# Layer norm of a pre-norm attention and expert layer: its two halves in two successive pairs, statistics by aggregation

## The edit

- Pairs 2 and 10 keep the statistics (VectorE) and the power (GpSimd). The shift, the four scaled copies and the turning go to pairs 3 and 11, at positions 0, 3 and 23; the high and low parts to the start of pairs 4 and 12.
- The routing that hangs on the second of these norms moves by a pair: logits in pair 12, gates in 13, their turning in 14, their parts in 15. TensorE's waits move accordingly; the one for the low part of the gates now stands ahead of the first use in the tail.
- The join of the two half statistics of each token block, by seven narrow operations over 128 x 4 in three dependent parts, becomes four `bn_aggr` (one per block) and one addition of epsilon. This holds for all four norms.

```diff
--- before.py
+++ after.py
@@ -29,9 +29,9 @@
 PE_AT = dict(proj_k=2, proj_q=8, proj_v=10, turn_max=18, turn_o=17, prep=23, wo=23)
 
 MAX_AT = {0: (1, 2), 2: (1, 3), 5: (2, 0), 7: (2, 1)}
-ACT_AT = dict(gate_row=0, hi_k=1, w_hi=0, hi_q=6, v_hi=8, o_hi=12, rexp=1, ln=11, ln_hi=0)
+ACT_AT = dict(gate_row=0, hi_k=1, w_hi=0, hi_q=6, v_hi=8, o_hi=12, rexp=1, ln=3, ln_hi=0)
 DVE_AT = dict(acc=0, rden0=4, lo_k=2, norm0=7, lo_q=8, v=10, rden1=9, norm1=9, row=13, o_lo=13, gates0=2,
-              gates1=3, gates2=4, gates3=10, gates4=11, x1=0, stats0=1, stats1=2, stats2=6, stats3=7, ln=10,
+              gates1=3, gates2=4, gates3=10, gates4=11, x1=0, stats0=1, stats1=2, stats2=6, ln=0,
               ln_lo=0, diff=0, bias=0, gate_lo=2)
 
 PE_FIRST = dict(turn_first=1, proj_k=2, proj_q=6, proj_v=10, turn_max=18)
@@ -409,13 +409,13 @@
                         weights_hi(EARLY + x)
                     if at == place["o_hi"] and x > 0:
                         o_hi(x - 1)
-                    if x % PAIRS == 2 and at == place["ln"]:
-                        ln_norm(1 + x // PAIRS, y_tok[:, 1, :, :] if x == 2 else xw)
-                    if x % PAIRS == 3 and at == place["ln_hi"]:
+                    if x % PAIRS == 3 and at == place["ln"]:
+                        ln_norm(1 + x // PAIRS, y_tok[:, 1, :, :] if x == 3 else xw)
+                    if x % PAIRS == 4 and at == place["ln_hi"]:
                         xT_hi(1 + x // PAIRS)
-                    if x == PAIRS + 4 and at == place["rexp"]:
+                    if x == PAIRS + 5 and at == place["rexp"]:
                         route_exp(0)
-                    if x == PAIRS + 6 and at == place["gate_row"]:
+                    if x == PAIRS + 7 and at == place["gate_row"]:
                         gate_hi(0)
 
             def gelu(k):
@@ -448,9 +448,7 @@
 
             def ln_stats(n, src, part):
                 if part > 0:
-                    dve.wait_ge(S["ln_chain"], n * 3 + part)
-                me, qe, mo, qo = (stats[:, :, f] for f in (1, 2, 4, 5))
-                mean, var, tmp = ln[:, 0, :], ln[:, 1, :], ln[:, 3, :]
+                    dve.wait_ge(S["ln_chain"], n * 2 + part)
                 if part == 0:
                     if n == B:
                         dve.wait_ge(S["x1_ok"], 1)
@@ -459,17 +457,12 @@
                 if part == 1:
                     if n > 0:
                         dve.wait_ge(S["xn_ok"], n)
-                    nc.vector.tensor_tensor(mean, me, mo, ALU.add)
-                    nc.vector.tensor_tensor(tmp, me, mo, ALU.subtract)
-                    ins = nc.vector.tensor_tensor(var, qe, qo, ALU.add)
-                if part == 2:
-                    nc.vector.tensor_scalar(mean, mean, 0.5, None, ALU.mult)
-                    nc.vector.tensor_scalar(var, var, 1.0 / D, EPS, ALU.mult, ALU.add)
-                    ins = nc.vector.scalar_tensor_tensor(out=tmp, in0=tmp, scalar=0.25, in1=tmp, op0=ALU.mult, op1=ALU.mult)
-                if part < 3:
+                    for t in range(NB):
+                        ins = nc.vector.bn_aggr(ln[:, 0:2, t], stats[:, t, :])
+                if part < 2:
                     ins.then_inc(S["ln_chain"], 1)
                 else:
-                    nc.vector.tensor_tensor(var, var, tmp, ALU.add).then_inc(S["var_ok"], 1)
+                    nc.vector.tensor_scalar(ln[:, 1, :], ln[:, 1, :], EPS, None, ALU.add).then_inc(S["var_ok"], 1)
 
             def ln_shift(n):
                 dve.wait_ge(S["rstd_ok"], n + 1)
@@ -591,7 +584,7 @@
             nc.vector.memset(warm[:, :], 0.0).then_inc(S["warm_ok"], 1)
             nc.vector.memset(stack[DH:DH + 1, 0:1, KB0:KB1 + 1, :], 1.0).then_inc(S["ones_ok"], 1)
             dve.wait_ge(y_in[0], 16)
-            for part in range(4):
+            for part in range(3):
                 ln_stats(0, y_tok[:, 0, :, :], part)
             ln_shift(0)
             weights_lo(0)
@@ -654,20 +647,20 @@
                         src = y_tok[:, 1, :, :] if n == 1 else xw
                         if n == 1 and at == place["stats0"]:
                             dve.wait_ge(y_in[1], 16)
-                        for part in range(4):
+                        for part in range(3):
                             if at == place[f"stats{part}"]:
                                 ln_stats(n, src, part)
-                        if at == place["ln"]:
-                            ln_shift(n)
-                    if x % PAIRS == 3 and at == place["ln_lo"]:
+                    if x % PAIRS == 3 and at == place["ln"]:
+                        ln_shift(1 + x // PAIRS)
+                    if x % PAIRS == 4 and at == place["ln_lo"]:
                         ln_lo(1 + x // PAIRS)
-                    if x == PAIRS + 4 and at == place["diff"]:
+                    if x == PAIRS + 5 and at == place["diff"]:
                         route_diff(0)
-                    if x == PAIRS + 4:
+                    if x == PAIRS + 5:
                         for part in range(5):
                             if at == place[f"gates{part}"]:
                                 route_gates(0, part)
-                    if x == PAIRS + 6 and at == place["gate_lo"]:
+                    if x == PAIRS + 7 and at == place["gate_lo"]:
                         gate_lo(0)
                     if x == X - 1 and at % 2 == 1 and s in DVE_P_LO:
                         dve.wait_ge(S["exp_ok"], x * 8 + s + 1)
@@ -954,8 +947,8 @@
                         project(x + 2, 1)
                     if at == place["proj_v"] and g + 1 < VG:
 
-                        if x % PAIRS == 3:
-                            pe.wait_ge(S["xT_lo_ok"], 2 + x // PAIRS)
+                        if x == 4:
+                            pe.wait_ge(S["xT_lo_ok"], 2)
                         if x == BIAS_PAIR + 1:
                             pe.wait_ge(S["b_out_ok"], 1)
                         if x == PAIRS + 2:
@@ -969,9 +962,9 @@
                         if g + 1 < VG:
                             pe.wait_ge(S["vlo_ok"], (g + 1) * NB + x % 4 + 1)
                         if x == PAIRS + 4:
+                            pe.wait_ge(S["xT_lo_ok"], 3)
+                        if x == PAIRS + 5:
                             pe.wait_ge(S["diff_ok"], 1)
-                        if x == PAIRS + 6:
-                            pe.wait_ge(S["gTl_ok"], 1)
                         turn_maxima(x + 1)
                     if at == place["turn_o"] and x > 0:
                         pe.wait_ge(S["o_ok"], 2 * x)
@@ -980,13 +973,13 @@
                         else:
                             pe.wait_ge(S["acc_ok"], x - 1)
                         turn_o()
-                    if at == place["prep"] and x in (2, PAIRS + 1, PAIRS + 2, PAIRS + 3, PAIRS + 5):
+                    if at == place["prep"] and x in (3, PAIRS + 1, PAIRS + 3, PAIRS + 4, PAIRS + 6):
                         pe.wait_ge(S["mrow_ok"], x + 1)
-                        if x % PAIRS == 2:
+                        if x % PAIRS == 3:
                             turn_ln(1 + x // PAIRS)
                         elif x == PAIRS + 1:
                             turn_x1(0)
-                        elif x == PAIRS + 3:
+                        elif x == PAIRS + 4:
                             route(0)
                         else:
                             turn_gates(0)
@@ -1032,6 +1025,7 @@
             up(1)
             out_proj(LAST)
             up(2)
+            pe.wait_ge(S["gTl_ok"], 1)
             spread_gates(1)
             spread_gates(2)
             for k in range(K_ALL):
```

## The program it belongs to

```python
# y: 16 x 512 x 128; 16 heads of 64; D = 128
x = L0_attn_y
x = x + attn(layernorm(x), Wq, bq, Wk, bk, Wv, bv, Wo, bo)   # softmax over 512 keys
x = x + ffn(layernorm(x), shared_up, shared_down, routed_up, routed_down, router_w)

def layernorm(x, eps=1e-5):
    m = mean(x, axis=-1); v = var(x, axis=-1)
    return (x - m) / sqrt(v + eps)
# ffn: 2 shared experts and 16 routed ones of width 64, exact GELU; gates are the
# four largest of softmax(x @ router_w.T), not normalised again
```

## Where the time went without the edit

| what | value |
|---|---|
| median of 3 runs | 265.26 us (264.22 to 266.32) |
| profiled execution, its own time | 262.77 us |
| span of its slowest core (4) | 260.3 us; the cores 255.1 to 260.3 us |
| mean granted TensorE clock, core 4; all cores | 0.971; 0.971 to 0.991 |
| PE busy | 228.7 us (88%) |
| DVE busy | 198.3 us (76%) |
| POOL busy | 171.9 us (66%) |
| ACT busy | 148.1 us (57%) |

### One profiled run, no edit

How to read it: one execution, slowest core, us unless ns; L and a number is a source line. 1 busy time by engine, 2 the same in 40 slices (tenths; PEclk the granted TensorE clock), 3 DMA queues, 4 the chain that set the end, 5 groups by cost and what they waited for, 6 DMA issues and landing times.

```text
span 260.3 us, 6132 instructions; the slowest of 8 cores (255.1 to 260.3 us)
## 1 busy us (share of the span) xinstructions
PE 228.7 (88%) x2370; PEld 120.6 (46%) x2414; DVE 198.3 (76%) x370; ACT 148.1 (57%) x253; POOL 171.9 (66%) x172
## 2 busy tenths in 40 slices
PE   8586778997799999999999998799999998879693
PEld 2122243554355556555555645455555675324330
DVE  4386683798677878878888889888987737678795
ACT  2542553763675757676575754775656675238330
POOL 1505383877368778887879987476767993475472
PEclk9797997999799999999999999999999999999998
DMA  6225556443133425343241424051523000000011
GB/s 136 69 61 108 142 127 192 100 97 71 42 73 95 102 62 122 83 86 86 56 84 41 93 45 105 8 107 24 115 55 73 3 0 4 0 3 0 0 40 40
DMA packets 19195, 17.88 MB, mean 69 GB/s; under 512 B 3424, under 2 KB 17376, under 8 KB 19168
## 3 DMA queue, kind: packets, MB, share of 16 engines
q1 hardware_dynamic: 18880, 17.48, 29.6%
q10 hardware_dynamic: 288, 0.02, 0.1%
HBM read 4.35 MB, written 0.52 MB: 19 GB/s over the span
## 4 chain that ended last, share of the span: by engine, by line
PE 57%; DVE 15%; SPq 9%; ACT 5%; issue 5%; DMA 3%; POOL 3%; another core or an unknown queue 0%; DVEq 0%; ACTq 0%
PE ps_s L915 9%; SPq L218 9%; PE ps_s L909 6%; PE ps_z L784 5%; PE ps_o L808 5%; PE ps_o L809 5%; PE ps_o L810 4%; PE ps_m L745 4%; PE ps_m L744 4%; PE ps_m L748 3%; DVE a L692 3%; PE ps_m L816 2%; ACT xn L362 2%; DMA stack<-mrow 2%; DVE mx L545 2%
## 5 line engine op out<-in xcount | busy, mean ns | idle before, releaser
L301 POOL TENSOR_TENSOR p_lo<-p 128x512 bf16<-128x512 f32 x126 | 129.0, 1041 | 50.4 <-ACT p L393 50.3
L393 ACT ACTIVATE p<-ps_s 128x512 f32<-128x512 f32 x128 | 76.1, 596 | 43.3 <-PE ps_s L915 40.6
L535 DVE TENSOR_REDUCE mx<-ps_z 128x2 f32<-128x1024 f32 x60 | 73.3, 1222 | 19.7 <-PE ps_z L784 19.5
L808 PE MATMUL ps_o<-vt,p 128*128 128x65 bf16 x512 | 60.5, 194 | 1.9 <-DVE o_sb L561 1.9
L809 PE MATMUL ps_o<-vt,p 128*128 128x64 bf16 x512 | 60.5, 196 | 0.0
L810 PE MATMUL ps_o<-vt,p_lo 128*128 128x65 bf16 x512 | 60.1, 194 | 0.0
L808 PEld LDWEIGHTS ps_o<-vt,p 128*128 128x128 bf16 x512 | 48.8, 98 | 17.2 <-DVE o_sb L561 3.8
L809 PEld LDWEIGHTS ps_o<-vt,p 128*128 128x128 bf16 x512 | 48.3, 98 | 12.6 <-issue 0.7
L915 PE MATMUL ps_s<-stack 65*128 65x512 bf16 x128 | 49.6, 387 | 3.7 <-DMA stack<-mrow 2.2
L810 PEld LDWEIGHTS ps_o<-vt,p_lo 128*128 128x128 bf16 x512 | 48.3, 100 | 0.0
L909 PE MATMUL ps_s<-stack 128*128 128x512 bf16 x101 | 39.0, 386 | 0.0
(11 more groups left out here) (158 smaller groups left out, 356.7 us busy)
## 6 DMA issues: line engine op xcount, KB each, us to landing
stack<-h_stage SPq DMA_DIRECT2D x32, 128.0 KB, 2.4
stack<-l_stage SPq DMA_DIRECT2D x64, 64.0 KB, 2.0
stack<-h_stage SPq DMA_DIRECT2D x64, 64.0 KB, 2.0
w<-w SPq DMA_DIRECT2D x12, 256.0 KB, 3.3
y_tok<-y SPq DMA_DIRECT2D x2, 256.0 KB, 3.9
x1T<-yT SPq DMA_DIRECT2D x1, 512.0 KB, 3.8
outT<-o_st SPq DMA_DIRECT2D x4, 128.0 KB, 1.8
stack<-mrow SPq DMA_DIRECT2D x15, 2.0 KB
```

The lines of the kernel that those rows point to most:

```text
L301: nc.gpsimd.tensor_tensor(p_lo[:, h, kc, :], p32[:, h, kc, :], p_hi(h, kc), ALU.subtract).then_inc(S["plo_ok"], 1)
L393: act.activation(p32[:, h, kc, :], ps_s[:, s % 2, :], ACT.Exp, scale=SCALE).then_inc(S["exp_ok"], 1)
L535: nc.vector.tensor_reduce(mx[:, x % 2, :, t], ps_z[:, :, :], AX.X, ALU.max).then_inc(S["max_ok"], 1)
L808: mm(d, ph, vh, start=(kc == 0 and t == 0), stop=False, skip_group_check=True)
```

## Measured

Change in run time: -3.9%.

The changed kernel takes 255.21 us (median; the kernel before, on the same chip, 264.84 us): ratio 0.9614, 95% interval 0.9544 to 0.9684. The profiled execution took 255.91 us; its cores span 249.7 to 253.8 us.

A forecast was written before the change was run, and what follows sets the result against it. TensorE was taken as the limit in the attention loop but not around the two inner norms; two thirds of 5.7 us, 3.8, less 0.6 gives 3.2 us, plus a little clock: 265.3 - 3.5 = 261.8 us, range 258.8 to 265.2.

The forecast's parts named there:

- The cause named: In one pair VectorE waits 1.23 us for the root, shift delays the row maximum, ScalarE waits 2.46 us before normalising.
- The stake: Around the two inner layer norms, at most about 5.7 us: extra idle 3.0 and 1.4 us, clock 1.3 us.
- Two thirds of it recovered: Of the 5.7 us around the two inner norms, 3.8 us recovered, less 0.6 us: 3.2 us.
- The aggregation counted as nothing: In the norms' join, four aggregations and one addition replacing seven narrow operations were counted as no gain.
- The price in pairs 3 and 11, 0.3 us each: ScalarE's four normalisations, 1.65 us between second and third exponential of the next pair, idle TensorE 0.3 us each.
- The feared way to the other side: In the next pair normalisation starves the third exponential, shift the first maximum: about 268 us; chance of over 1% slower 0.07.
- Moving the routing by a pair, counted as nothing: Routing behind the second inner norm moves one pair later, counted as no cost.
- The clock: After the first pause a granted clock of 0.74 over 65.00:71.50, worth another 1.3 us.

## Review

### Why the prediction was wrong: the right pause, priced too low, and a join that was not free

The prediction was 261.8 us (258.8 to 265.2), a gain of 3.5 us; the kernel took 255.21 us, 9.6 us less than before. In what follows a pair is one of the 16 stages of the main loop, with eight exponentials on ScalarE; its length runs from its first exponential to that of the next pair and is the median over the eight cores of one profiled execution.

**The main cause of the measured gain.** Half a chain of a layer norm no longer has to finish in the pair in which it begins. Before, the root stood in GpSimd's in-order queue behind the low part of the fifth probability block, in pair 2 also behind one of weights. From there the rest followed in a row. Timeline of the kernel before, core 4, pair 2:

```profile
60.37 1.06 POOL L301 TENSOR_TENSOR p_lo<-p 128x512 bf16<-128x512 f32 x1 [0.41 <-ACT p L393]
61.39 1.16 POOL L281 TENSOR_TENSOR w_lo<-w,w_hi 128x512 bf16<-128x512 f32 x1
62.51 1.02 POOL L267 TENSOR_TENSOR ln<-ln,mhalf 128x4 f32<-128x4 f32 x1
...
66.14 0.57 ACT L346 ACTIVATE oT_hi<-ps_m 128x512 bf16<-128x512 f32 x1
...
66.61 1.06 ACT L393 ACTIVATE p<-ps_s 128x512 f32<-128x512 f32 x2
```

With the shift (63.56 us) and the copies (64.58 us) between the root and the output's copy (L346), the seventh of the pair's eight exponentials on ScalarE started 5.09 us after the sixth; in the changed kernel it is 1.82 us. Pairs 2 and 10 went from 16.53 and 14.63 to 11.45 and 11.52 us, 8.2 us of the 9.6. With the old join of seven operations put back but the chain still spread, the kernel took 258.85 us; with the aggregation alone in the old arrangement 264.08 us (264.54 us for the kernel before beside it), no gain. So spreading carries about 6 us by itself, and the join adds about 3 us (2.7 us by the traces, 3.6 us by the medians) only once the chain is spread. That waiting in the pair is what counts was tried three ways. With shift and copies in the next pair, but late, at their old positions, the kernel took 257.58 us. With them behind the urgent work in the same pair, and the aggregation, it took 260.06 us or more in each of four executions, and TensorE waited 1.8 us for the turning's input in pair 10. With the aggregation in the old arrangement and only the root moved ahead in GpSimd's queue, it took 257.89 us, 6.2 us less than without that move.

**The cause named: right.** The prediction put the pause down to VectorE waiting for the root, the shift ahead of the row maximum and ScalarE's copies behind it. All of these waits are gone in the trace after, and TensorE is busy 11.41 of the 11.45 us of pair 2.

**The stake: too small.** The prediction read at most 5.7 us from idle shares in windows of 58 to 71.5 us and 162.7 to 169.5 us; the two pairs gave 8.2 us. The second window cut pair 10, which ran from 152.6 to 167.2 us, in the middle: over the whole pair TensorE (core 4) was idle for 2.53 us, not 1.5. And idle time is not the whole of a pause: TensorE's busy time of that pair fell by another 0.65 us (12.03 to 11.38 us) for the same work. Pair length against an ordinary pair (14.6 against 11.3 to 11.9 us) would have given its stake, about 3 us, at once.

**Two thirds of it recovered: wrong for the change as a whole.** All of it was: both pairs are as short as their neighbours (11.45 and 11.52 us), because nothing of the second half is left in them. Spreading with the old join gave 6.0 of the 8.2 us (pairs of 12.53 and 12.59 us), so the share is not far off for the spreading alone; the other 2.1 us came from the join, which the prediction counted as nothing.

**The aggregation counted as nothing: wrong, though true of it alone.** Kernel before, core 4, pair 2: rows of VectorE, rows of GpSimd, and TensorE's wait between 58 and 62 us (total us, times, longest):

```profile
56.45 0.82 DVE L462 TENSOR_TENSOR ln<-stats 128x4 f32<-128x4 f32 x1
57.19 0.15 DVE L463 TENSOR_TENSOR ln<-stats 128x4 f32<-128x4 f32 x1
57.27 1.01 DVE L464 TENSOR_TENSOR ln<-stats 128x4 f32<-128x4 f32 x1
...
59.40 0.58 DVE L466 TENSOR_SCALAR ln<-ln 128x4 f32<-128x4 f32 x1
...
60.04 0.41 DVE L561 TENSOR_TENSOR o_sb<-ps_o,rden 128x256 f32<-128x256 f32 x1
```

```profile
56.21 2.04 POOL L301 TENSOR_TENSOR p_lo<-p 128x512 bf16<-128x512 f32 x2 [0.95 <-ACT p L393]
58.92 1.04 POOL L301 TENSOR_TENSOR p_lo<-p 128x512 bf16<-128x512 f32 x1 [0.67 <-ACT p L393]
```

```profile
PE ps_o L808 <- DVE o_sb L561: 0.8, 1, 0.8
```

Three of the seven narrow operations took 0.82, 1.01 and 0.58 us beside GpSimd's low parts. Behind them in VectorE's queue stood the output's normalisation (o_sb), for which TensorE waited: from the fifth exponential of the pair to the sixth it took 1.83 us instead of 0.80. In the old arrangement the aggregation only moved that microsecond to the root: the step that holds the wait for it grew by 1.0 us in both pairs (the wait in pair 2 from 1.23 to 3.03 us on core 4). With the chain spread nothing absorbs it, and the join is worth 1.1 us in each of the two pairs and 0.5 us in the tail.

**The price in pairs 3 and 11, 0.3 us each: right for one, nearly nothing for the other.** They took 11.92 us against 11.87 and 11.64 us, 0.3 us together where 0.6 was forecast. The feared way to the other side, the four copies starving the third exponential until the time is about 268 us, did not come. The third exponential of pair 3 is late (2.03 us behind the second against 0.81), but the next two follow sooner (1.05 and 1.05 against 1.88 and 1.46 us), so the delay is made good.

**Moving the routing by a pair, counted as nothing: nearly so.** Pair 12 became 0.2 us shorter, pair 13 0.1 us and pair 14 0.4 us longer (9.03 against 8.60 us; the same 9.03 or 9.04 us in the other two kernels with the chain spread).

**The clock: right in kind.** Five of eight cores had a stretch at half clock (1.2 GHz) between 64 and 71 us before, none had one there after; pair 2 took 15.7 us on the cores without it and 16.4 to 17.0 us on those with it, so it cost them 0.7 to 1.3 us, where 1.3 us was forecast.

What stays open: the terms above, 8.2 + 0.5 - 0.3 - 0.3 us, make about 8.1 us. The profiled executions differ by 6.5 us in span and 6.9 us in time (262.77 against 255.91 us), the medians by 9.6 us. The profiled execution of before was shorter than each of its timed ones (264.22 to 266.32 us). In the traces, the changed kernel has its first exponential 1.4 us later and pair 1 1.4 us longer in the median, with six cores at half clock around 41 us against three before. Whether that early stretch has to do with the change was not tried.

### What to carry to other kernels

Between in-order engines a short chain that must begin and end in one stage can cost its queueing rather than its work, as here: look at what stands ahead of each link in its engine's queue, and give the chain a stage boundary where the longest wait is, so that the consumer comes when the result is long there. Price such a pause by the length of the whole stage against a neighbour without it, not by idle shares of hand-picked windows. A saving ahead of a wait can show nothing until the wait itself is removed (here 2.7 to 3.6 us, and none alone), so try such parts together as well as alone.

### What the runs showed of the hardware

A narrow VectorE operation with two inputs in SBUF could last until the GpSimd operation beside it ended. In the rows of pair 2 of the kernel before, the two additions over 128 x 4 elements that took 0.82 and 1.01 us ended at 57.27 and 58.28 us, GpSimd's two low parts at about 57.2 and 58.25 us; a third one between them took 0.15 us. The shift lasts 0.16 us ahead of the loop and 0.99 us in pair 2, where GpSimd's next low part starts 0.07 us ahead of it (63.49 and 63.56 us). Four aggregations, each with one input, issued while GpSimd worked on low parts, took 0.37 us together. The tile ln in the changed kernel (count, duration in ns min/median/max, first and last start in us):

```profile
L461 DVE BATCH_NORM_AGGREGATE ln<-stats x16: 148/150/184, 6.2 to 223.4; 128x2 f32<-128x6 f32 x16
L465 DVE TENSOR_SCALAR ln<-ln x4: 170/177/365, 6.6 to 223.6; 128x4 f32<-128x4 f32 x4
L267 POOL TENSOR_TENSOR ln<-ln,mhalf x4: 1011/1017/1025, 6.8 to 223.9; 128x4 f32<-128x4 f32 x4
L469 DVE SCALAR_TENSOR_TENSOR ln<-ln x4: 150/190/331, 7.9 to 226.3; 128x4 f32<-128x4 f32 x4
```

No aggregation took more than 184 ns, while of the old join's additions the slowest took 1006 ns. The Trainium skill, page "SBUF — State Buffer", section "Who interferes with whom", says that a VectorE instruction with two SBUF inputs contends with a GpSimd instruction that reads SBUF, and that one with at most one SBUF input, outside the two-port modes, does not; by that rule the traces agree, 1006 against 184 ns. The old join's first scaling, a tensor_scalar with one input, took 0.58 us in pair 2 and ended with the low part beside it (59.98 and 59.96 us); whether it ran in such a mode no run here shows. In the loop, a shift that is released by GpSimd's root meets GpSimd's next operation, which starts at the same moment: it took 0.99 to 1.00 us wherever it waited for the root in pair 2 or 10.

GpSimd's root over 128 x 4 elements takes 1.01 to 1.03 us, as long as a low part over 128 x 512 (1.04 us); so its place in the queue is that of a full block.
